# A transformer block on eight cores: one DMA queue kept for the q/k/v exchange, weight loads moved to another queue and spread over the slots

## What was changed

The later x tiles, and jobs 0 to 14, are issued by GpSimd: the x tiles 2 and 3 and job 0 once the first part of the modulation matrix has landed, and job j at slot 2(j-1). SyncE waits with the second and third part of qkv_w for the same landing and has no job. Jobs are worked off one per two slots up to the fc1 weights; the modulation jobs that stood in slots 5 to 14 now stand in slots 6 to 22, and proj moves from slots 17, 19 and 21 to 24, 26 and 28. `POOL_LOWS` is empty, so VectorE makes all low halves. The first 16 rounds use one PSUM bank for the scores instead of two, and the other is free for transposes. The gates (G) move from slot 16 to 23.

```diff
@@ -49,12 +49,13 @@
 W2_FIRST = W1_FIRST + W1_JOBS
 JOBS = W2_FIRST + W2_JOBS
 
-POOL_LOWS = (14, 16, 18, 20, 22, 24, 26)
+POOL_LOWS = ()
 
 ROUNDS_FROM = 17
 NORM_FROM = (None, 5, 12, 26)
-SPARE_BANKS = (7, 3, 4)
-ROOMS = ("S0 S1 A0 A1 A2 A3 A4 S0 S1 A0 " "G0 G1 G2 " "S0 S1 S0 S1 S0 S1 S0 S1 S0 S1 " "S0 S1 R0 R1 R2 S0 S1 S0 S1").split()
+X_LOADS = {1: 4, 3: 5, 5: 6, 7: 7}
+SPARE_BANKS = (7, 4, 3)
+ROOMS = ("S0 S1 A0 A1 A2 A3 A4 S0 S1 A0 " "A1 A2 A3 " "S0 S1 S0 S1 S0 S1 S0 S1 S0 S1 " "S0 S1 R0 R1 R2 S0 S1 S0 S1").split()
 
 EVACUATED = {"U": "u", "V": "v", "P": "p", "M": "m", "D": "d"}
 
@@ -105,7 +106,8 @@
             last_use["W"] = n
         else:
             quiet = not any(k in s_at or k - 1 in t_at for k in range(n - 1, n + 4))
-            bank = min(SPARE_BANKS if quiet else SPARE_BANKS[:1], key=lambda k: last_use.get(k, -9))
+            spare = SPARE_BANKS[:3 if quiet else 2 if n < first_m[0] - 2 else 1]
+            bank = min(spare, key=lambda k: last_use.get(k, -9))
             if n - last_use.get(bank, -9) < 2 and not must:
                 return
             last_use[bank], last_use[step], turn_banks[step, a, b] = n, n, bank
@@ -119,7 +121,7 @@
     def job(j, n):
         put(("J", j, 0))
         later = [i for i in range(j + 1, JOBS) if ROOMS[i] == ROOMS[j]]
-        if later:
+        if later and later[0] >= W1_FIRST + 2:
             loads.setdefault(n + 1, []).append(later[0])
 
     turn_banks.update({("L", 0, k): SPARE_BANKS[k] for k in range(3)})
@@ -128,11 +130,10 @@
     put(("le", 0, 0), ("le", 0, 1), ("le", 0, 2))
 
     splits = {0: [(1, 0), (1, 1)], 1: [(1, 2), (1, 3)], 2: [(1, 4)], 3: [(2, 0)], 4: [(2, 1)], 5: [(2, 2)], 6: [(2, 3)], 7: [(2, 4)]}
-    job_slots = {5: (0,), 6: (1,), 7: (5,), 8: (2,), 9: (6,), 10: (3,), 11: (7,), 12: (4,), 13: (8,), 14: (9,), 17: (10,), 19: (11,), 21: (12,),
-                 27: (13,), 29: (14,), 31: (15,), 33: (16,), 36: (17,), 38: (18,), 41: (19,), 43: (20,), 46: (21,), 48: (22,)}
-    job_slots[first_m[0]] = (23,)
-    job_slots.update({first_m[0] + 1 + k: (24 + k,) for k in range(JOBS - 24)})
-    loads[6] = [j for j in range(JOBS) if ROOMS[j][0] == "G"]
+    job_slots = {6: (0,), 7: (1,), 8: (2,), 10: (3,), 12: (4,), 14: (5,), 16: (6,), 18: (7,), 20: (8,), 22: (9,), 24: (10,), 26: (11,), 28: (12,)}
+    job_slots.update({30 + 2 * k: (W1_FIRST + k,) for k in range(W1_JOBS)})
+    job_slots.update({first_m[0] + k: (W2_FIRST + k,) for k in range(W2_JOBS)})
+    loads.update({2 * (j - 1): [j] for j in range(1, W1_FIRST + 2)})
     loads[first_m[0] + 1] = [j for j in range(JOBS) if ROOMS[j][0] == "R"]
     for n, unit in enumerate(main):
         if unit[0] == "U" and unit[2] == 0:
@@ -150,6 +151,8 @@
             put(("te", t_at[n], 0))
         for j in loads.get(n, ()):
             put(("l", j, 0))
+        if n in X_LOADS:
+            put(("x", X_LOADS[n], 0))
         if n in s_at:
             g = s_at[n]
             put(("E", g, 0))
@@ -176,7 +179,7 @@
                 last_use["W"] = n
         for j in job_slots.get(n, ()):
             job(j, n)
-        if n == 16:
+        if n == 23:
             turns += [("G", k, 0) for k in range(3)]
         if n < 3 * 13 and n % 13 == 11:
             moves += [(n, ("q", n // 13, k)) for k in range(6)]
@@ -211,7 +214,7 @@
     MSA = 2 * D
     BP = 96
     BN = 7 * D // BP + 2 * HEADS
-    F_BANKS, SLOTS = 3, 6
+    F_BANKS, SLOTS, SINGLE_S = 3, 6, 4 * GT
     BANK_S, BANK_T, BANK_O, BANK_L = 3, 5, 6, 7
     IDENTITY_SET, ROWS_CLEAR, CONSTANTS = 4, 10, 22
     assert REM == 64 and -(-D // P) == KC and T == NT * P and D == TB * DH and MLP == 2 * JOB and MF == 2 * PAIRS and 2 * D == QK_TILES * P
@@ -385,14 +388,17 @@
         def turn_bank(at):
             return turn_banks[at]
 
-        before_turn, before_round, in_bank, rounds_so_far = {}, {}, {}, 0
+        def round_bank(g):
+            return BANK_S + g % 2 if g >= SINGLE_S else BANK_S
+
+        before_turn, before_round, in_bank, rounds_in = {}, {}, {}, {}
         for at in order:
             if at in turn_banks and at[0] in "LGXN":
-                before_turn[at] = (in_bank.get(turn_bank(at), 0), rounds_so_far if turn_bank(at) != BANK_L else 0)
+                before_turn[at] = (in_bank.get(turn_bank(at), 0), rounds_in.get(turn_bank(at), 0))
                 in_bank[turn_bank(at)] = turn_at[at] + 1
             if at[0] == "S":
-                before_round[at[1]] = in_bank.get(BANK_S + at[1] % 2, 0)
-                rounds_so_far = at[1] + 1
+                before_round[at[1]] = in_bank.get(round_bank(at[1]), 0)
+                rounds_in[round_bank(at[1])] = at[1] + 1
 
         units = [at for at in order if at[0] in "UVPM" or (at[0] == "D" and at[2] == 0)]
         fill_at = {at: n for n, at in enumerate(units)}
@@ -427,6 +433,9 @@
         x_rows = x[0].rearrange("(p i) d -> p i d", i=NT)
         out_rows = out[0].rearrange("(p i) d -> p i d", i=NT)
         block = ctx.enter_context(nc.Block())
+
+        def load_x(engine, t):
+            engine.dma_start(tok[:, x_slot(t), :], x_tiles[t // TQ, t % TQ]).then_inc(x_in[t], 16)
 
         def load_job(engine, j):
             earlier = [i for i in range(j) if ROOMS[i] == ROOMS[j]]
@@ -449,24 +458,17 @@
             sp.dma_start(cond_c[:, 0:KF], cond[:, 0:KF * P].rearrange("a (c p) -> p (a c)", p=P), allow_slow_non_contiguous=True).then_inc(cond_in, 16)
             sp.dma_start(cond_c[0:REM, KF:KC], cond[:, KF * P:D].rearrange("a p -> p a"), allow_slow_non_contiguous=True).then_inc(cond_in, 16)
 
-            def load_x(t):
-                sp.dma_start(tok[:, x_slot(t), :], x_tiles[t // TQ, t % TQ]).then_inc(x_in[t], 16)
-
             for t in range(TQ):
-                load_x(t)
+                load_x(sp, t)
             for n, cols in enumerate(WQ_PARTS):
+                if n == 1:
+                    sp.wait_ge(ada_in[KF], 32)
                 for c in range(KF):
                     sp.dma_start(wq_stage[:, c, cols], qkv_w[c * P:(c + 1) * P, cols]).then_inc(wq_in[n][c], 16)
                 for r in (slice(0, REM), slice(REM, P)):
                     sp.dma_start(wq_stage[r, KF, cols], qkv_w[KF * P:D, cols]).then_inc(wq_in[n][KF], 16)
-            for t in range(TQ, 3 * TQ):
-                load_x(t)
-
             def load_residual(t):
                 sp.dma_start(tok[:, x1_slot(t), :], x_rows[:, t, :]).then_inc(xres_in[t], 16)
-
-            for j in range(7):
-                load_job(sp, j)
 
             def load_masks(c):
                 for k in range(2):
@@ -511,10 +513,7 @@
                                  v_dram[c, b * R + i * TB:b * R + (i + 1) * TB].rearrange("t h c -> h t c")).then_inc(v_loaded[a], 16)
                 if step == "le" and b == 2:
                     sp.wait_ge(turn_mm, turn_at["L", a, 2] + 1)
-                    if a == 0:
-                        load_x(6)
-                        load_x(7)
-                    else:
+                    if a:
                         load_residual(2 * a - 2)
                         load_residual(2 * a - 1)
                 if step == "d" and a % 2:
@@ -589,6 +588,10 @@
             bias_to(0, wq_l[:, KF, WQ_PARTS[2]], REM, qkv_bias_in)
             bias_to(1, wp_l[:, KF, :], REM, proj_bias_in)
             bias_to(2, bias_rows, 0, fc2_bias_in)
+            pool.wait_ge(ada_in[KF], 32)
+            for t in range(TQ, 2 * TQ):
+                load_x(pool, t)
+            load_job(pool, 0)
             constant(pool.memset(xa_b[REM:P, :], 0.0))
             constant(pool.memset(xa_b[REM:REM + 2, :], 1.0))
             constant(pool.memset(mask[:, 0, :], 0.0))
@@ -619,6 +622,10 @@
                     bias_to(3, w1_l[:, KF, :], REM, fc1_bias_in)
                 if step == "l":
                     load_job(pool, a)
+                if step == "x":
+                    if a >= 3 * TQ:
+                        pool.wait_ge(turn_mm, turn_at["L", 0, 2] + 1)
+                    load_x(pool, a)
                 if step == "J" and a in POOL_LOWS:
                     h, l, rows = jobs[a][1]
                     pool.wait_ge(job_high, high_count[a])
@@ -721,7 +728,7 @@
                         act.wait_ge(t_mm, a - 1)
                     for k in range(4):
                         at = slice(k * P, (k + 1) * P)
-                        last = act.activation(probs[:, a % 2, at], ps[:, BANK_S + a % 2, at], ACT.Exp, bias=shift[:, a % 2, k:k + 1],
+                        last = act.activation(probs[:, a % 2, at], ps[:, round_bank(a), at], ACT.Exp, bias=shift[:, a % 2, k:k + 1],
                                               scale=SCALE / QSCALE ** 2)
                     last.then_inc(exp_done, 1)
                 if step == "te":
@@ -873,7 +880,7 @@
                     dve.wait_ge(s_mm, a + 1)
                     if a >= 2:
                         dve.wait_ge(shift_done, a - 1)
-                    dve.tensor_reduce(negmax[:, a % 2, :], ps[:, BANK_S + a % 2, :].rearrange("p (k c) -> p k c", k=4), AX.X, ALU.max,
```

(7 more changed lines are left out.)

## The computation

```python
# per core: x (1024, 576), D = 576, 16 heads of 36, MLP = 2304
ada = silu(c) @ ada_w + ada_b
shift_msa, scale_msa, gate_msa, shift_mlp, scale_mlp, gate_mlp = split(ada, 6)

def attention(x):
    qkv = (x @ qkv_w + qkv_b).reshape(n, t, 3, H, DH)
    attn = einsum('nthd,ntkd->nthk', q * DH ** -0.5, k)     # over the heads of one token
    out = einsum('nthk,ntkd->nthd', softmax(attn), v)
    return out.transpose(0, 2, 1, 3).reshape(n, t, d) @ proj_w + proj_b

x = x + gate_msa * attention(layernorm(x) * (1 + scale_msa) + shift_msa)
h = layernorm(x) * (1 + scale_mlp) + shift_mlp
x = x + gate_mlp * (gelu(h @ fc1_w + fc1_b) @ fc2_w + fc2_b)
```

## Where the time went without the edit

| what | value |
|---|---|
| time, median of 3 runs | 540.99 us (540.33 to 541.89) |
| profiled execution, its own time | 545.03 us |
| its span, slowest core (all: 528.2 to 543.5) | 543.5 us |
| granted TensorE clock, mean of that core (all: 0.903 to 0.961) | 0.906 |
| PE busy | 433.6 us, 80% |
| DVE, ACT, POOL busy | 265.4, 195.3, 100.9 us |
| SyncE's DMA queue (q1) | 32.13 MB |
| GpSimd's DMA queue (q0) | 14.21 MB |
| DVE L840, low half of a weight of 128x1152 | 1.35 us each |
| POOL L626 and L628, the same in two instructions, 252 to 290 us | 3.15 to 3.37 and 2.37 us |
| DVE L932 over the whole span, and in 248 to 292 us | 803 ns and 1133 ns each |

### One profiled run, no edit

The page is one execution under the profiler, slowest core; times in us unless marked ns, Lnnn a source line. Parts: engine busy times, 40 slices in busy tenths (PEclk is TensorE's granted clock), DMA queues, the critical chain, the costliest instruction groups (busy, mean ns, idle before and its releaser), DMA issues.

```text
span 543.5 us, 10424 instructions; the slowest of 8 cores (528.2 to 543.5 us)
## 1 busy us (share of the span) xinstructions
PE 433.6 (80%) x3680; PEld 356.1 (66%) x3680; DVE 265.4 (49%) x519; ACT 195.3 (36%) x431; POOL 100.9 (19%) x118
## 2 busy tenths in 40 slices
PE   0005747719999889787978988999988999999997
PEld 0005535516878768566857766987766888888875
DVE  0064829725645665464986653344653343424311
ACT  1051546316446464554435451314451311211100
POOL 5062006600024334444810000000000000000000
PEclk9999978667768777679989998999998999999999
DMA  7967626983364368536411034200000000010000
GB/s 174 220 174 198 182 84 173 228 211 90 76 164 107 108 143 253 121 115 181 147 44 45 1 70 128 66 1 2 2 23 1 24 2 1 1 45 1 2 23 22
DMA packets 42006, 49.65 MB, mean 91 GB/s; under 512 B 20850, under 2 KB 30594, under 8 KB 41092
## 3 DMA queue, kind: packets, MB, share of 16 engines
q1 hardware_dynamic: 37170, 32.13, 23.2%
q0 software_dynamic: 4128, 14.21, 9.2%
q10 hardware_dynamic: 658, 2.66, 1.8%
HBM read 39.26 MB, written 9.44 MB: 90 GB/s over the span
## 4 chain that ended last, share of the span: by engine, by line
PE 53%; DMA 14%; DVE 12%; issue 9%; ACT 9%; SPq 2%; POOL 1%; DVEq 0%; ACTq 0%; POOLq 0%
PE ps L1124 18%; PE ps L1139 16%; DMA qk_by_features<-qk_out 6%; PE ps L1107 5%; DMA tok<-x 5%; PE ps L1044 3%; DMA shared<-qk_by_features 3%; PE ps L1036 3%; ACT probs L724 2%; PE ps L954 2%; PE ps L948 1%; DVE negmax L876 1%; PE ps L1070 1%; ACT ln_h L647 1%; DVE shared L930 1%
## 5 line engine op out<-in xcount | busy, mean ns | idle before, releaser
L1139 PE MATMUL ps<-w_q,shared 128*128 128x288 f16 x864 | 114.7, 291 | 0.0
L1139 PEld LDWEIGHTS ps<-w_q,shared 128*128 128x128 f16 x864 | 85.7, 100 | 21.8
L1036 PE MATMUL ps<-ln_h,w_q 128*128 128x256 f16 x324 | 52.3, 319 | 15.8 <-DVE qk_out L857 6.9
L1124 PE MATMUL ps<-ln_h,w_h 128*128 128x256 f16 x360 | 51.8, 275 | 5.8 <-DVE v_out L869 2.9
L1036 PEld LDWEIGHTS ps<-ln_h,w_q 128*128 128x128 f16 x324 | 36.4, 114 | 26.0 <-issue 17.5
L557 POOL TENSOR_TENSOR rstd<-mv,epsilon 128x2 f32<-128x2 f32 x8 | 2.0, 249 | 266.3 <-DVE mv L767 266.2
L755 ACT ACTIVATE gelu<-ps 128x512 f32<-128x512 f32 x36 | 21.4, 594 | 67.5 <-PE ps L1124 59.7
L948 PE MATMUL ps<-ones,w_h 128*128 128x1 f32 x40 | 8.3, 332 | 45.6 <-DVE w_h L806 45.6
L1124 PE MATMUL ps<-ln_l,w_h 128*128 128x256 f16 x288 | 43.7, 275 | 0.0
L1124 PE MATMUL ps<-ln_h,w_l 128*128 128x256 f16 x288 | 43.7, 275 | 0.0
L1124 PEld LDWEIGHTS ps<-ln_h,w_h 128*128 128x128 f16 x360 | 35.3, 99 | 11.2 <-issue 6.8
(11 more groups left out here) (170 smaller groups left out, 800.2 us busy)
## 6 DMA issues: line engine op xcount, KB each, us to landing
stage<-L_cond_fc_w POOLq DMA_DIRECT2D x14, 576.0 KB, 5.7
shared<-qk_by_features SPq DMA_DIRECT2D x24, 288.0 KB
tok<-x SPq DMA_DIRECT2D x16, 288.0 KB, 5.5
qk_by_features<-qk_out SPq DMA_DIRECT2D x36, 128.0 KB, 3.0
shared<-L_cond_qkv_w SPq DMA_DIRECT2D x12, 288.0 KB, 17.1
w_l<-L_cond_ada_w ACTq DMA_DIRECT2D x4, 576.0 KB, 10.8
w_l<-L_cond_ada_w SPq DMA_DIRECT2D x4, 576.0 KB, 18.9
v_by_heads<-v_out SPq DMA_DIRECT2D x8, 288.0 KB, 5.6
```

The lines of the kernel that those rows point to most:

```text
L1036: last = pe.matmul(ps[:, fill_bank(step, a, b), 0:QT], wa[:, b * P:(b + 1) * P], xa, start=(i == 0), stop=(i == PASSES - 1))
L1124: last = pe.matmul(ps[:, fill_bank(step, a, b), u * QT:(u + 1) * QT], wa[:, m * P:(m + 1) * P], xa, start=(i == 0), stop=(i == PASSES - 1))
L1139: last = pe.matmul(ps[:, bank, 0:HALF], ga[:, m, u * P:(u + 1) * P], wa[:, m, cols], start=(m == 0 and i == 0), stop=False)
```

## Timing with the edit

New time over old: 0.9962, so close to no change.

The kernel after takes 538.74 us (median of 20 runs) against 540.66 us for the kernel before. The ratio is 0.9962, with a 95% interval of 0.9945 to 0.998: faster by 0.4%, where 3% was forecast. Medians and ratios leave disturbed runs out or hardly feel them. The profiled execution took 538.32 us, and its slowest core is core 7.

A forecast was written before the change was run, and what follows sets the result against it. The prediction took the first quarter of the span to be bound by transfers, not arithmetic. Its terms summed to 20 - 4 + 2 = 18 us from 541, giving 523 us, with 511 to 536 us holding it 8 times in 10.

The forecast's parts named there:

- The step that failed: Attention rounds: about six modulation jobs and proj moving in, with the single score bank, were charged 4 us.
- the jobs moved in among the attention rounds: About six modulation jobs and proj; each job of about 1.2 us can delay a maximum or exponent; 4 us with single bank.
- the single score bank: Attention rounds: one PSUM bank for the scores, counted within the 4 us charged for the jobs moved in.
- crowding and the bank: Attention rounds: jobs moved in among them and the single score bank, together charged 4 us.
- the exchange: First quarter, q/k store and reload: about 6 us of TensorE's first wait and 9 to 10 us of the second go.
- the sum: Whole kernel: 20 - 4 + 2 = 18 us gained from 541 us.
- The head: Start of the kernel: x tiles land sooner with two thirds of qkv_w held back, counted as 4 us gained.
- The low halves: All on VectorE: seven times 1.35 us off the critical path, L932 loses its stretch from 803 to 1133 ns; 2 us gained.

## Afterwards

### Why the prediction was wrong: the gain came, and a kept wait gave most of it back

**The outcome and its main cause.** The forecast was 523 us with a range of 511 to 536; measured were 538.74 us, 0.4% under the 540.66 of before. There are gains: median over the cores, the first q/k unit starts 2.1 us sooner, the first attention round comes 9.1 us sooner after it, and the stage from the first fc1 to the first fc2 unit is 5.6 us shorter. The attention stage between them grew from 123.1 to 136.8 us. Its cause is a wait that the diff doesn't touch: ahead of the second quarter's reload of q/k, SyncE waits until the proj weights are split. The change splits them seven slots later, so SyncE stands still for 17.7 us on core 7. It works in order, so the q/k stores behind that wait stand still too; the three output buffers stay full and TensorE stops for 10.7 us at 162 us (10.7 to 13.7 us on the eight cores). With that one wait taken out of the new kernel it took 524.69 us and the stage 123.0 us. With proj moved to the late slots in the kernel before, and nothing else, it took 553.31 us, 11.9 us more.

**The step that failed.** The prediction charged 4 us for the jobs moved in among the attention rounds, as instructions of about 1.2 us that stand in front of a maximum or an exponent, and for the single score bank. Without that wait the stage took 123.0 us against 123.1 before, although it then holds two more units of proj products (14.1 against 9.4 us of matmuls on core 7) and four more low halves on VectorE; five more of them, alone in the kernel before, made it 2.1 us longer. So crowding and the bank cost nothing on balance; no run took either by itself. The 123.1 is a little high, because two cores of that execution had a granted clock of 0.76 and 0.77; the other six have a median of 122.3. The late proj jobs cost 13.8 us by another road, the semaphore that another engine's queue waits on: by the means over the cores, TensorE was idle 10.6 us longer and its matmuls took 3.2 us longer at a lower granted clock. The code of that wait stood beside the diff, and the prediction read it only as part of the exchange. Had the term been 13.8, the sum would have come to 20 - 13.8 + 2 = 8 us, and to 533 us, inside the range. Most of the other 6 us is in the terms below, two of them too large and one too small.

**The exchange, a second miss.** The prediction took away 6 us of TensorE's wait for a q/k store and 9 to 10 us of its wait for the first reload of q/k, 15 to 16 in all, because seven weight jobs leave SyncE's queue. The stage up to the first round did get 9.1 us shorter, but mostly for reasons that the prediction didn't name. In medians over the cores, the wait for the store shrank from 6.9 to 3.5 us, and the wait for the reload grew from 11.0 to 12.6 us: 1.8 us together. The waits for VectorE's half of a v result fell by 3.2 us and those for layernorm by 1.7, and TensorE's busy time fell by 2.8 us, at a granted clock of 0.82 to 0.92 instead of 0.75 to 0.86. That the stage still gave more than half of what was forecast is luck. No run shows which part of the change gave these. The jobs left one queue for another and still ran beside the exchange: on core 7 GpSimd issued jobs 7 to 12 between 92.8 and 101 us, while the reload was issued from 91.9 to 96.2 us. Some of them were meant for slots behind the first round, which started in slot 17 and at 114.2 us; nothing holds GpSimd to TensorE's slots. Held back until the reload had landed, in the new kernel without that wait of SyncE, they let it through (a wait of 6.6 instead of 15.4 us); then TensorE waited 11.9 us for the reload of v, and the time was 3.3 us worse. So for this reload the bytes that another queue moves beside it count, and not only what stands in its own. The Trainium skill, "DMA: Bandwidth & Descriptors", section "Issuing engines are not separate DMA queues", says that transfers of any issuing engine run on the same 16 DMA engines and interleave there. By that rule, the trace agrees: a q/k store still took 10.27 us with no weight job in its own queue.

**The head.** The prediction counted 4 us from x tiles that land sooner; the first q/k unit came 2.1 us sooner. VectorE starts on the first x tile at 21.5 us instead of 22.2, median over the cores. The tile of 24.87 us that the prediction read headed the chain of waits on two cores of eight only; on the other six of before, and on six after, the chain begins with a part of qkv_w (19.18 us to land on core 7 before, 17.99 after).

**The low halves.** The prediction gave them 2 us. Alone in the kernel before they gave 4.45 us (536.95 against 541.4). The mechanism was named rightly, VectorE's subtraction stretched by GpSimd, but sized by one of its two instructions only: the cast ahead of it was stretched as well, from 0.41 to as much as 3.34 us, and both stand between gelu and the fc2 products. The Trainium skill, "SBUF — State Buffer", section "SBUF: two separate sides", describes an exclusive lock on one port pair, between a GpSimd instruction and a VectorE one that is in a two-port mode, or has two inputs in SBUF while GpSimd's reads SBUF: whichever starts first has the pair for its whole instruction, and the other waits. The trace agrees: the stretched instructions, casts and subtractions of two SBUF inputs, end 0.3 to 0.5 us after GpSimd's, and one with an input in PSUM, amid the same GpSimd instruction, took 0.29 us.

### What to carry to other kernels

When a job moves to another slot, list every engine that waits on its semaphore, and ask of each wait whether its reason still holds; an in-order queue that waits for the moved job holds back everything behind it. Moving transfers to another queue frees the first one's order but not the DMA engines, so look at the bytes in the stretch before counting on a shorter transfer. An instruction shared out to GpSimd can cost VectorE more than it saves: here it saved 1.35 us and stretched a cast and a subtraction that met it by 4 to 5 us in the fc1 stage, but did not stretch the instructions of the attention rounds, which read PSUM. Read a wait on all cores before giving it a term: on one core a row can be the exception.

### What was not expected of the hardware

- VectorE beside GpSimd: a cast of 128x512 took 3344 ns at most with low halves on GpSimd and 428 ns at most with none there, eight times less, at the same shape.
- A stall cost more than its own length: with 10.7 us of standing still in it, the attention stage of core 7 had TensorE busy 109.33 us for 969 matmuls at a granted clock of 0.86; with the stall gone, 105.55 us for as many at 0.91.
- The granted clock before differed much between cores that run the same program: from 122 to 250 us it was 0.76 on core 0 (span 543.5 us) and 0.96 on core 2 (528.2 us). After, cores 0, 2, 5 and 7 had 0.87 to 0.89 there. No run shows why.
